# Three of eight units of each tile multiplied on GpSimd, and delta and delta*u kept in rows of 1025 columns

**Trace summary.** The page is one execution under the profiler, slowest core; times in us unless marked ns, Lnnn a source line. Parts: engine busy times, 40 slices in busy tenths (PEclk is TensorE's granted clock), DMA queues, the critical chain, the costliest instruction groups (busy, mean ns, idle before and its releaser), DMA issues. The chain is left out here.

```text
span 37434.6 us, 335995 instructions
## 1 busy us (share of the span) xinstructions
PE 27489.6 (73%) x77616; PEld 7503.9 (20%) x77616; DVE 33867.2 (90%) x18423; ACT 19017.1 (51%) x23286; POOL 31107.2 (83%) x7776
## 2 busy tenths in 40 slices
PE   5777777777766777777777766777777777766777
PEld 2111111111122111111111112111111111112114
DVE  6999999999977999999999977999999999976993
ACT  4555555555534555555555534555555555534551
POOL 1999999999962999999999962999999999974994
PEclk7888888888878888888888878888888888877886
DMA  4666666666675666666666675666666666675665
GB/s 152 165 165 168 165 164 166 164 163 165 165 232 174 165 164 165 163 165 164 165 163 163 164 227 174 165 164 163 166 164 166 163 165 165 164 230 184 165 163 176
DMA packets 2388306, 6376.98 MB, mean 170 GB/s; under 512 B 691536, under 2 KB 836304, under 8 KB 2376400
## 3 DMA queue, kind: packets, MB, share of 16 engines
q1 hardware_dynamic: 2386640, 6362.76, 63.4%
HBM read 2961.86 MB, written 764.47 MB: 100 GB/s over the span
## 5 line engine op out<-in xcount | busy, mean ns | idle before, releaser
L1262 POOL TENSOR_TENSOR h<-h,c 128x2048 f32<-128x2048 f32 x4992 | 20800.0, 4176 | 2260.4 <-DVE h L1062 1988.6
L1062 DVE TENSOR_TENSOR_SCAN h<-decay,state,slot 128x1024 f32<-128x1024 f32 x6656 | 15625.1, 2348 | 814.5 <-ACT state L1206 33.2
L968 PE MATMUL psy<-h,t_fold 128*32 128x512 f32 x40000 | 11515.0, 746 | 0.0
L898 PE MATMUL slot<-bc,pick 96*128 96x512 bf16 x13328 | 4969.0, 466 | 7855.6 <-DVE h L1058 4802.3
L1036 DVE TENSOR_TENSOR slot<-du,slot 128x1024 f32<-128x1024 f32 x6656 | 8048.1, 1209 | 675.1 <-PE slot L898 569.1
L1101 ACT ACTIVATE decay<-delta,na 128x1024 f32<-128x1024 f32 x6664 | 7570.4, 1145 | 1817.4 <-DVE h L1062 1640.1
L1283 POOL TENSOR_TENSOR made<-du,b 128x2048 f32<-128x2048 f32 x1664 | 7531.6, 4526 | 151.3 <-DMA b<-bcdram 121.9
L1058 DVE TENSOR_TENSOR_SCAN h<-slot,state,made 128x1024 f32<-128x1024 f32 x3328 | 7609.3, 2327 | 4.6 <-ACT slot L1101 4.5
L1101 ACT ACTIVATE slot<-delta,na 128x1024 f32<-128x1024 f32 x3328 | 3716.7, 1117 | 6373.7 <-DVE h L1062 6367.5
L968 PEld LDWEIGHTS psy<-h,t_fold 128*32 128x32 f32 x40000 | 2165.1, 127 | 7917.9 <-issue 7576.5
L898 PEld LDWEIGHTS slot<-bc,pick 96*128 96x128 bf16 x13328 | 868.5, 104 | 13935.0 <-DVE h L1058 7655.2
(11 more groups left out here) (111 smaller groups left out, 18699.7 us busy)
## 6 DMA issues: line engine op xcount, KB each, us to landing
delta<-delta SPq DMA_DIRECT2D x10048, 128.0 KB, 2.6
du<-du SPq DMA_DIRECT2D x10048, 128.0 KB, 2.7
c<-bcdram SPq DMA_DIRECT2D x6720, 128.0 KB, 2.8
b<-bcdram SPq DMA_DIRECT2D x6688, 128.0 KB, 3.0
u<-useq SPq DMA_DIRECT2D x212, 1536.0 KB, 6.6
yseq<-ybuf SPq DMA_DIRECT2D x624, 512.0 KB, 2.9
ya<-yseq SPq DMA_DIRECT2D x420, 512.0 KB, 4.3
yb<-yseq SPq DMA_DIRECT2D x360, 512.0 KB, 5.3
```

The costliest lines, as they stand in the source:

```text
L898: mm = pe.matmul(slot[s % 2][:, cols], pick[:, rows_of, :], bc[q % 2][:, cols], start=True, stop=True)
L968: mm = pe.matmul(psy[rows, cols], T["fold"][:, :], h[v % H_RING][:, c, cols], start=(v % QUADS == 0), stop=(v % QUADS == QUADS - 1), skip_ ...
L1062: dve.tensor_tensor_scan(out, decay[s % DECAY_RING][:, order], slot[s % 2][:, order], first, ALU.mult, ALU.add).then_inc(sem["h_ready"], 1)
L1262: pool.tensor_tensor(both[:, :, 0:CH], both[:, :, 1:], c4[g][:, order].unsqueeze(1).broadcast_to((P, 2, CH)), ALU.mult)\
```

**Timings so far.**

- median of 3 runs: 37435.4 us
- the profiled execution, its own time: 37436.43 us
- its span in the profile: 37434.6 us
- VectorE busy: 33867.2 us (90%)
- GpSimd busy: 31107.2 us (83%)
- PE matmul busy: 27489.6 us (73%)
- ScalarE busy: 19017.1 us (51%)
- DMA queue, share of 16 engines: 63.4%

**Task.**

```python
delta = softplus(dts + bias)                  # [b, k, d, l]
dA    = exp(delta[..., None] * A)             # decay, 16 states n for each channel d
dBu   = (delta * u)[..., None] * B            # delta*u*B
def step(h, inp):
    h = dA_t * h + dBu_t                      # recurrence along l
    y = einsum('bkdn,bkn->bkd', h, C_t)       # gate by C, sum over the 16 states
    return h, y
```

**Patch.** GpSimd multiplies the units 2, 5 and 7 of each tile (18 of the 48 of a body) where it multiplied every third (16 of 48). `delta` gets rows of 1025 columns and is written and read from column 1 on; `du4` gets rows of 1025 columns as well, the DMA writes from column 1 on and VectorE and GpSimd read from there. `du`, `delta4`, `b4` and `made` keep their layout.

```diff
-POOL_EVERY, POOL_LEAD = 3, 2
+POOL_UNITS, POOL_LEAD = (2, 5, 7), 2
...
-    on_pool = [v for v in range(BU) if v % POOL_EVERY == POOL_EVERY - 1]
+    on_pool = [v for v in range(BU) if v % TILE_UNITS in POOL_UNITS]
...
-        delta, du, ybuf = sb("delta", [P, CH]), sb("du", [P, CH]), sb("ybuf", [P, CH])
-        delta4, du4 = ring("delta4_", DELTA_RING, (P, 2, CH)), ring("du4_", DU_RING, (P, 2, CH))
+        delta, du, ybuf = sb("delta", [P, CH + 1]), sb("du", [P, CH]), sb("ybuf", [P, CH])
+        delta4, du4 = ring("delta4_", DELTA_RING, (P, 2, CH)), ring("du4_", DU_RING, (P, 2, CH + 1))
...
-                def spread_pair(dst, signal, src, j):
+                def spread_pair(dst, signal, src, j, at=0):
...
-                            sp.dma_start(dst[GROUP * r:GROUP * r + GROUP, c, :],
+                            sp.dma_start(dst[GROUP * r:GROUP * r + GROUP, c, at:at + CH],
...
-                    spread_pair(delta4[j % DELTA_RING], delta_in[j % DELTA_RING], delta, j)
+                    spread_pair(delta4[j % DELTA_RING], delta_in[j % DELTA_RING], delta[:, 1:], j)
...
-                    spread_pair(du4[j % DU_RING], du_in[j % DU_RING], du, j)
+                    spread_pair(du4[j % DU_RING], du_in[j % DU_RING], du, j, 1)
...
-                    dve.tensor_tensor(slot[s % 2][:], du4[j % DU_RING][:, s % 2, :], slot[s % 2][:], ALU.mult)\
+                    dve.tensor_tensor(slot[s % 2][:], du4[j % DU_RING][:, s % 2, 1:], slot[s % 2][:], ALU.mult)\
...
-                    act.copy(delta[:], psc[:]).then_inc(sem["delta_ready"], 1)
+                    act.copy(delta[:, 1:], psc[:]).then_inc(sem["delta_ready"], 1)
...
-                    pool.tensor_tensor(du[:], delta[:], u[q][:, t, :], ALU.mult).then_inc(sem["du_ready"], 1)
+                    pool.tensor_tensor(du[:], delta[:, 1:], u[q][:, t, :], ALU.mult).then_inc(sem["du_ready"], 1)
...
-                    pool.tensor_tensor(made[k % MADE_RING][:], du4[j % DU_RING][:],
+                    pool.tensor_tensor(made[k % MADE_RING][:], du4[j % DU_RING][:, :, 1:],
```

**Outcome.** Run time went down by 2.4%.

The changed kernel takes 36540.54 us (median of 4 runs, 36523.66 to 36546.95) against 37438.7 us before (median of 4 runs): a ratio of 0.976, 95% interval 0.9743 to 0.9777, some 898 us less. The forecast was 36,920 us with 37,360 to 36,740 as its range; the gain is 1.75 times the 512 us that were summed.

The account below looks back on a forecast made before the run. VectorE was taken to bound the scan stages. Its 512 us of shed multiplies, counted nearly whole against the kernel before (37438.7 us), with nothing for the row shift, gave about 36,920 us, range 36,740 to 37,360.

Parts of the forecast that it names:

- VectorE sets the pace and sheds 208 x 2.46 = 512 us: Scan stages: VectorE, the limiting engine, loses the multiplies of 208 units at 2.46 us each, 512 us, taken nearly whole.
- VectorE runs its multiplies and scans back to back: Stretch of the scan stages: VectorE busy 4811 of 5000 us, its 2616 multiplies and scans following one another without gaps.
- The row shift (rows of 1025 columns read from column 1) buys slack, not time: GpSimd's product: if it fell from 4.526 us to the gate's 4.176, GpSimd would shed 655 us, mostly slack.
- GpSimd at 49.34 us a tile level with VectorE: Per tile of eight units: GpSimd rises from 47.83 to 49.34 us, VectorE falls from 50.35 to 49.53, so they come out level.
- a wait of 3 us for B as the way to slower: GpSimd waiting 3 us for unit 2's B in each of 624 tiles: about 38,250 us; chance of slower 0.18.
- GpSimd catches up in units 0 and 1, where it only gates: Start of each tile: GpSimd, lagging by most of a unit, recovers in units 0 and 1, with only gating there; no size given.

**Why the prediction was right in its direction and short in its size.**

**What made the kernel faster.** Two gains of VectorE, which sets the pace in the scan stages. Its multiplies and scans take 534.5 us less, as 208 more of the 4992 units no longer have their multiply there; and it idles 393.5 us less before its multiplies (675.1 us before, 281.6 after). The main part of the second, 314 us, is 293 waits of about 1.07 us for TensorE's spread of B into a PSUM slot. They went because the first GpSimd unit of a tile, in place 0 or 1 in two tiles of three before, is now in place 2 of every tile (a tile has eight units, in places 0 to 7). At the start of a tile TensorE has two delta projections to make. If GpSimd's unit is in place 0 or 1, both PSUM slots hold its decay just then, the projections and a fold come ahead of the spread for unit 2, and that spread is late: all 299 waits inside the stages of the kernel before, 319.7 us, stand before the first multiply of a unit 2, behind a GpSimd unit in place 0 (169) or 1 (130). With GpSimd's unit in place 2 no spread is wanted there. A tile with none of its units 0, 1 and 2 on GpSimd was not tried.

**Step by step.**

- *VectorE sets the pace and sheds 208 x 2.46 = 512 us:* right. Its busy time in multiplies and scans fell by 534.5 us.
- *VectorE runs its multiplies and scans back to back ("with 2616 multiplies and scans back to back"), so that only its busy time can fall:* this step failed. VectorE was busy 4811 of the 5000 us, and the 3.8% of idle time were left in the sum as if they stayed, a term of nothing; what it measured is 393.5 us less idle time before the multiplies. The trace before named it: 675.1 us before the multiplies, 569.1 of them for TensorE's slot, 249.4 of these at the starts of the four stages and 319.7 before units 2. The sum asked what a moved unit costs and not what it stands next to. Four runs show that it is the place, with the projections ahead of the spread, and not the rows. With 16 of 48 units on GpSimd as before, but none in place 0 or 1, the kernel took 37,193 us, 256 less than before, and the waits for the slot fell to 309 us, none of them before a unit 2. With 16 again and place 0 in five tiles of six it took 37,809, and they rose to 751 us (371 of them before a unit 2; another 189 us are waits for a late product). With the units of the change in rows of 1024 columns it took 36,574, with waits for the slot of 267 us. And with the units as before but the projections cut to 64 columns in 512 it took 37,114, 335 less, with waits of 256 us. A run that moved GpSimd's units one place earlier, to 1, 4 and 6, does not bear on it: its 37,347 us, 806 more than the change, hold 812 us of waits for the spread of `du`.
- *The row shift (rows of 1025 columns read from column 1) buys slack, not time:* right. It cut the product from 4.53 to 4.17 us, as was held possible from the 4.18 us of GpSimd's gate (h times C); alone it changed the time by a factor of 1.0008 (0.9998 to 1.0017). On top of the moved units there are 33 us between 36,574 and 36,541 us, and the intervals of the two (0.9751 to 0.9784 and 0.9743 to 0.9777 of before) overlap.
- *GpSimd at 49.34 us a tile level with VectorE, a wait of 3 us for B as the way to slower:* the level was right, the danger was not. With rows of 1024 columns GpSimd was busy 98.4% of a stretch and the kernel still took only 36,574 us. The wait for B did come, but in one tile of three and not in all 624: 208 products of the change waited 723.6 us, four of them, at the starts of stages, 123.4 us and the other 204 some 2.9 us each. VectorE has no wait of any size for a product; the products stand two units ahead, and a shorter lead was not tried.
- *GpSimd catches up in units 0 and 1, where it only gates:* misread. With products made two units ahead for 2, 5 and 7 it multiplies at units 0, 3 and 5, makes `du` at 4 and only gates at 1, 2, 6 and 7. The sum for a tile does not hang on it.

The way to the missing term was open in the profile: the 569.1 us are in the row of VectorE's multiplies. The Trainium skill, "Perfetto Trace Analysis", "Optimization Strategy", says to take the engine that limits, look for the gaps between its slices and find what it waits for there. This case's trace bears it out: the gaps of about a microsecond on an engine that is 96% busy were worth 314 us of the 898.

**The clock's part.** In the kernel before, what stands ahead of a late spread can run slowly. One such spread starts at 4217.69 us, behind a GpSimd unit in place 0, whose two scans end at 4210.38; from 4208.20 on TensorE makes the spread of unit 1, the two projections and a fold. Three stretches (the last columns are TensorE's granted clock, the DMA's share and GB/s):

```profile
4208.20:4209.20 1.00, 1.00 (x3) 0.16 (x3) 1.00 (x1) 1.00 (x2) 1.00 (x1) 0.51 0.00 0
4211.16:4213.90 2.74, 2.74 (x5) 0.63 (x4) 2.61 (x3) 0.50 (x1) 2.74 (x1) 0.50 0.85 191
4217.69:4219.00 1.31, 1.31 (x6) 0.38 (x4) 0.30 (x1) 1.28 (x2) 1.31 (x1) 0.71 0.96 256
```

The clock was at the lower level, 1.2 GHz, after TensorE had stood 3.24 us during the two scans, and rose within the last stretch. A fold of eight matmuls that takes 1.91 us later (at 4219.02, granted clock 1.00) took 3.63 us at 4214.13 (0.50). So the low clock lengthens what stands in front of the spread; no run kept the clock up with everything else as it was, so its share of the 314 us is open. Open too is what VectorE waits for in the 103 us for which the profile names no releaser and which fell to 25 us: all of them stand before the first multiply of a loop body of 48 units.

**What to carry to other kernels.**

When work is moved between engines in a repeating pattern, look at where in the period the moved pieces land, not only at how many there are: a piece that holds the buffers of an in-order engine should not come just ahead of that engine's extra work. The idle time in front of the busiest engine's commonest instruction, with what ended it, is a term of the sum. An engine that is busy 98% of a stage was not the limit here; its products stand two units ahead of their use.

**What the runs showed of the hardware that was not expected.**

GpSimd's float32 product of 2048 elements took 4526 ns with `du4` in rows of 1024 columns and 4169 ns with `du4` read from column 1 of rows of 1025, 8% less, in 1664 to 1872 instructions of each kernel; `du` (1024 elements, `delta` shifted alike) stayed at 2354 and 2346 ns. Only the layout of the input was changed; why it helps the one and not the other was not tried. VectorE's multiply, which reads the same `du4`, stayed at 1209 and 1207 ns, and the spreads by DMA landed in 2.6 us (`delta`) as before and in 2.9 us (`du`, 2.7 before).

The Trainium skill, "GPSIMD Engine Reference", gives 4497 ns for a float32 `tensor_tensor` add of 2048 elements (section 3.1, "Elementwise — side-by-side cycle accounting"). The 4526 ns agree with it. The Trainium skill, the same page, calls approximately 2.5 cycles an element the architectural floor of an operation with two inputs (section 2.1, "Instruction dispatch"). An estimate from that page, at the 1.2 GHz of its section 1, "Specifications", makes the floor 2048 x 2.5 / 1.2 = 4267 ns; the 4169 ns of the shifted rows are below it, and so are the gate's 4176 ns, so the measurement decides.
